# First gather stage of a graph network in four groups of 32 partitions, turned by VectorE instead of TensorE

## The chip, the cores and the metric

One core of a Trainium2 chip runs the whole kernel. The metric is the device time of one execution in microseconds (us), lower is better. The kernel before took 5912.57 us (median of 3 runs, 5907.83 to 5919.14). Engines: TensorE (PE in the profile, its weight loads PEld), VectorE (DVE), ScalarE (ACT), GpSimd (POOL), SyncE (SP, which only issues DMAs here).

## What is computed

Two graph layers over 12500 nodes of 64 channels and 212500 edges that are sorted by their target `dst`; the kernel pads the edges to 212992 (EP).

```python
h = relu(layernorm(x))                                     # stage 1
x = x + segment_max(relu([h[dst], h[src]-h[dst]] @ W1 + b1) @ W2 + b2, dst)   # stages 1 to 3
h = relu(layernorm(x))                                     # stage 3
m = relu(batchnorm([h[src], edge_attr] @ W1a + b1a))       # stages 4 and 5
x = x + mlp_b([h, segment_sum(m @ W2a + b2a, dst)])        # stages 5 and 6
```

The layer of the first gather stage is split: stage 1 makes two tables per node, `recv_table` (what a target brings) and `send_table` (what a source brings), so that an edge's hidden vector is the relu of one row of each.

## The kernel before

The program is six phases, written out without loops, with all engines meeting between them.

Stage 1 (lines 238 to 643) makes the masks, finds each node's first edge, makes the two tables, fills `recv_edges` (one 64-channel row per edge in device memory) with a very low floor (52 DMAs of 1 MB on SP), and then GpSimd scatters each node's receive row to the row of its first edge, 100 indirect DMAs. The source indices are loaded by ScalarE's queue at the very start (lines 458 to 463) and turned at the end by TensorE, with VectorE copying (L637 to L642), into `src_cols`: one column of 128 indices for each gather.

Stage 2 (lines 648 to 799) is the first gather stage. The edges are cut into two halves of 64 partitions each. A step handles one block of 512 edges of either half; there are 208 steps (`HB`). In a step

- GpSimd issues 8 indirect DMAs (L711), each fetching 128 rows of `send_table` into `send_in`, which has room for 4 steps (U = 4); ahead of them it waits for `send_turned`, which says that the step 4 before has been read;
- SP loads the block of `recv_edges` and the mask, and stores the result rows;
- TensorE turns the receive rows (4 transposes, L738), spreads the mask over the partitions by a product (L740), turns the sent rows (4 transposes, L743), multiplies by W2 (L723) and turns the maxima back into rows (4 transposes, L731);
- ScalarE copies the mask out of PSUM (L754), does the relu (L765) and copies the turned-back rows (L760);
- VectorE runs along the edges with two scans, one that carries each target's receive row over its edges (`fill`, L788) and one that takes the running maximum of the messages (`maximum`, L780), and adds the sent rows between them (`join`, L795).

Each engine's order is fixed by `pipeline(engine, steps, unroll, [(lag, part), ...])`: in every round the listed parts run in order, a part with lag n for the step n rounds back. TensorE: message (lag 1), turn_back (2), turn_in (0); VectorE: maximum (1), fill (0), join (0).

Stage 3 (lines 801 to 891) gathers each node's maximum (100 indirect DMAs, L844), joins it with the running maximum at the cut between the two halves (`with_mid`, L874 and L876), adds the bias, normalizes and stores `norm_table`. Stage 4 (to line 1096) is the second gather stage, which also issues 1664 indirect DMAs (L978), with the indices in the same `src_cols`. Stages 5 and 6 do the running sum, the last products and the output.

Of the kernel before, what the change touches and what calls it, by code (L numbers as in the profile page):

```python
# [20 lines left out]
P = 128  # L21
# [70 lines left out]
def gnn_kernel(nc, x, src, dst, edge_attr, W1, b1, W2, b2, W1a, b1a, g1a, be1a, W2a, b2a,  # L92
# [14 lines left out]
    HB = NBLK // 2  # L107
    MID = HB * BLK
# [10 lines left out]
    assert FULL_NI < NI <= 128 and REST > 0 and NBLK % 8 == 0 and HB % 4 == 0  # L119
# [30 lines left out]
    with stack:  # L150
# [24 lines left out]
        spans_mid = tensor(stack, "spans_mid", [P, NI])  # L175
        chunks_needed = tensor(stack, "chunks_needed", [1, NI], I32)
        mids = tensor(stack, "mids", [P, 2], I32)
        sel2 = tensor(stack, "sel2", [2, P], BF16)
# [8 lines left out]
        src_cols = node_sums[:, src_at:src_at + NBLK * J].bitcast(I32).rearrange("p (k j) -> p k j", j=J)  # L187
        spare_at = src_at + NBLK * J
        assert NI * P >= 2 * NI * C and NI * HID >= spare_at + 4 * BLK + CO + NI
# [38 lines left out]
        with ExitStack() as s1:  # L228
# [12 lines left out]
            src_rows = tensor(s1, "src_rows", [P, 4, BLK], I32)  # L241
            src_rows_f = node_sums[:, spare_at:spare_at + 4 * BLK].rearrange("p (g c) -> p g c", c=BLK)
            floor_tile = node_sums[:, spare_at + 4 * BLK:spare_at + 4 * BLK + CO]
            smaller = tensor(s1, "smaller", [P, NS, GRP], BF16)
            signs = tensor(s1, "signs", [P, NS, NGRP], BF16)
            node_m = node_sums[:, spare_at + 4 * BLK + CO:spare_at + 4 * BLK + CO + NI]
# [12 lines left out]
            end_piece, over_mid = tensor(s1, "end_piece", [1, NI]), tensor(s1, "over_mid", [1, NI])  # L259
            fills_needed = tensor(s1, "fills_needed", [1, NI // 2], I32)  # L260
            degree, skip, last_edge, spans = (tensor(s1, n, [P, NI]) for n in ("degree", "skip", "last_edge", "spans"))
            second = tensor(s1, "second", [P, NI])
            mids_f = tensor(s1, "mids_f", [P, 2])
# [12 lines left out]
            ps_src = ps_first[:, 1, :].rearrange("p (j q) -> p j q", j=J)  # L276
# [8 lines left out]
            src_f_made, src_turned, src_made = (sem(n) for n in ("src_f_made", "src_turned", "src_made"))  # L285
# [21 lines left out]
            def _(sp):  # L307
# [29 lines left out]
                for s in range(2):  # L337
                    sp.wait_ge(floor_out[s], 16 * (FILLS // 2))
                    sp.sem_inc(filled, 1)
                sp.wait_ge(masks_made, 2)  # L340
# [5 lines left out]
                sp.dma_start(recv_edges[1:2, :], mid_row[0:1, :]).then_inc(mid_out, 16)  # L346
# [4 lines left out]
            def _(pool):  # L351
                nc.gpsimd.iota(node_i[:, :], [[P, NI]], base=0, channel_multiplier=1).then_inc(nodes_numbered, 1)
                nc.gpsimd.memset(nodes[:, FULL_NI:NI, :], 0.0).then_inc(nodes_padded, 1)
                nc.gpsimd.memset(src_rows[:, 3, :], 0).then_inc(src_padded, 1)
                nc.gpsimd.memset(ident[:, :], 0.0).then_inc(consts, 1)
                nc.gpsimd.memset(sel2[:, :], 1.0).then_inc(consts, 1)
                pool.wait_ge(consts, 2)
# [152 lines left out]
            def _(dve):  # L510
# [75 lines left out]
                def to_row(result, edges, add):  # L586

                    once.link(nc.vector.tensor_scalar(second[:, :], edges, MID - 0.5, float(1 - 2 * MID), ALU.is_gt, ALU.mult))
                    if add is not None:
                        once.link(nc.vector.tensor_tensor(second[:, :], second[:, :], add[:, :], ALU.add))  # L590
# [812 lines left out]
```

## Time and profile before

| | us |
|---|---|
| median of 3 runs | 5912.57 |
| the profiled execution | 5950.78 |
| its span, first to last instruction | 5949.0 |
| stage 1 | 352 |
| stage 2, until GpSimd's last gather has been issued | 2356 |
| stage 2, its tail | 30 |
| stage 3 | 165 |
| stage 4 | 2397 |
| stages 5 and 6 | 649 |

Busy shares of the span: TensorE 42%, VectorE 34%, ScalarE 23%, GpSimd 60%; the 16 DMA engines move 117 GB/s in the mean. The profile's times come from one execution that was recorded; register, branch, semaphore and DMA-issuing instructions don't count as busy, except that GpSimd's indirect DMAs are shown as its work. "issue" as a releaser means that the engine waited for nothing that the profile shows; "remote" stands where the profile gives no engine's or DMA's record as what ended the wait. PEclk is the granted TensorE clock as a share of 2.4 GHz, so 0.50 is 1.2 GHz.

### The profile page before, as it was taken

To read this page: it belongs to the slowest core of one execution; us is meant where nothing else is said; L and a number is where in the kernel's file an instruction comes from. 1 tells how busy PE (TensorE), PEld (TensorE's weight loads), DVE (VectorE), ACT (ScalarE), POOL (GpSimd) and SP (SyncE) were. 2 spreads that over 40 slices of the span, in tenths; PEclk is the share of its full clock that TensorE was granted. 3 is DMA by queue.
4 is the path that set the end of the run, shared out by engine and by line. 5 is a ranking of instruction groups with operands and counts; after the bars stand their busy time and mean duration, and the time that the engine had idled before them with its cause. 6 is when DMAs were issued, how large, how long until landed. Compare 5 with 4: busy or idle time off the path is not lost. (4 is left out here: it accounts for less than half of the span.)

```text
span 5949.0 us, 31647 instructions
## 1 busy us (share of the span) xinstructions
PE 2498.3 (42%) x8675; PEld 1492.5 (25%) x8675; DVE 2042.3 (34%) x2739; ACT 1385.9 (23%) x2486; POOL 3562.3 (60%) x3776
## 2 busy tenths in 40 slices
PE   2114444444434444442144443444344434447766
PEld 1002222222222222221022222222222222225545
DVE  5212222222222222224322222222222222259995
ACT  6101111111111111111011111111111111138884
POOL 5566666666666666666566666666666666621112
PEclk9975556566666666665566665666666566668897
DMA  9512222222222222222233333333333333359993
GB/s 361 151 40 70 69 69 73 66 70 72 69 68 71 70 69 73 66 73 52 51 87 98 87 97 87 97 96 93 94 86 98 87 97 87 97 199 418 424 421 130
DMA packets 351116, 696.71 MB, mean 117 GB/s; under 512 B 133445, under 2 KB 190543, under 8 KB 304247
## 3 DMA queue, kind: packets, MB, share of 16 engines
q1 hardware_dynamic: 204908, 558.27, 25.5%
q0 software_dynamic: 119328, 128.91, 10.8%
q10 hardware_dynamic: 26706, 7.50, 0.6%
q8 instruction: 73, 1.20, 0.1%
q14 instruction: 101, 0.83, 0.0%
HBM read 349.70 MB, written 344.74 MB: 117 GB/s over the span
## 5 line engine op out<-in xcount | busy, mean ns | idle before, releaser
L978 POOL DMA_INDIRECT pairs<-norm_table,node_sums x1664 | 1569.9, 943 | 821.3 <-issue 476.2
L711 POOL DMA_INDIRECT send_in<-send_table,node_sums x1664 | 1569.9, 943 | 786.3 <-issue 481.7
L998 PE MATMUL ps_hid<-pairs_t,w1a 128*128 128x512 f32 x832 | 673.4, 904 | 1152.5 <-issue 664.2
L723 PE MATMUL ps_msg<-hidden,w_twice 128*128 128x512 f32 x416 | 421.6, 1116 | 1343.2 <-ACT hidden L765 863.3
L1082 DVE TENSOR_SCALAR hid<-ps_hid,vec 128x512 f32<-128x512 f32 x416 | 311.7, 749 | 1759.4 <-remote 996.4
L1030 ACT COPY pairs_t<-ps_pairs 128x512 f32<-128x512 f32 x416 | 243.6, 586 | 1610.6 <-DMA recv_edges<-node_sums 1283.3
L788 DVE TENSOR_TENSOR_SCAN filled<-mask,filled,ps_recv 128x512 f32<-128x512 f32 x208 | 266.2, 1280 | 903.1 <-ACT mask L754 731.8
L754 ACT COPY mask<-ps_mask 128x512 f32<-128x512 f32 x208 | 121.7, 585 | 1650.7 <-remote 900.3
L1215 DVE TENSOR_TENSOR_SCAN total<-ps_mask,total,hid 128x1024 f32<-128x1024 f32 x208 | 488.8, 2350 | 49.0 <-PE ps_mask L1165 25.4
L998 PEld LDWEIGHTS ps_hid<-pairs_t,w1a 128*128 128x128 f32 x832 | 179.0, 267 | 1230.1 <-issue 710.6
L780 DVE TENSOR_TENSOR_SCAN maxima<-mask,maxima,ps_msg 128x512 f32<-128x512 f32 x208 | 266.2, 1280 | 590.8 <-PE ps_msg L723 295.5
L991 PE MATMUL ps_pairs<-ident,pairs 128*128 128x128 f32 x1664 | 357.8, 356 | 237.5 <-ACT pairs L1035 145.1
L723 PEld LDWEIGHTS ps_msg<-hidden,w_twice 128*128 128x128 f32 x416 | 101.0, 302 | 1404.3 <-ACT hidden L765 895.0
L991 PEld LDWEIGHTS ps_pairs<-ident,pairs 128*128 128x128 f32 x1664 | 288.4, 190 | 534.0 <-issue 338.0
L1151 POOL DMA_INDIRECT node_sums<-hid_edges,end_idx x100 | 94.3, 943 | 485.6 <-SPq L1136 478.9
L1174 PE MATMUL ps_back<-ident,total 128*128 128x128 f32 x1664 | 273.3, 315 | 159.8 <-DVE total L1215 102.5
L1174 PEld LDWEIGHTS ps_back<-ident,total 128*128 128x128 f32 x1664 | 239.0, 202 | 252.9 <-DVE total L1215 156.8
L1085 DVE BATCH_NORM_STATS2 stats<-hid 128x6 f32<-128x512 f32 x416 | 288.3, 693 | 14.3
L1188 ACT ACTIVATE hid<-hid,shift,gain 128x1024 f32<-128x1024 f32 x208 | 257.9, 1241 | 84.6 <-DMA hid<-hid_edges 84.5
L738 PE MATMUL ps_recv<-ident,recv_in 128*128 128x128 f32 x832 | 207.3, 400 | 147.0 <-DMA mask_in<-same_max 147.0
L765 ACT ACTIVATE hidden<-joined 128x512 f32<-128x512 f32 x208 | 130.8, 629 | 534.2 <-issue 298.1
L731 PEld LDWEIGHTS ps_back<-ident,maxima 128*128 128x128 f32 x832 | 183.7, 229 | 230.7 <-issue 229.8
(174 smaller groups left out, 2958.8 us busy)
## 6 DMA issues: line engine op xcount, KB each, us to landing
hid_edges<-hid SPq DMA_DIRECT2D x104, 1024.0 KB
hid<-hid_edges SPq DMA_DIRECT2D x104, 1024.0 KB
hid_edges<-rows SPq DMA_DIRECT2D x104, 1024.0 KB
recv_edges<-node_sums SPq DMA_DIRECT2D x52, 1024.0 KB
recv_in<-recv_edges SPq DMA_DIRECT2D x208, 256.0 KB
max_edges<-max_rows SPq DMA_DIRECT2D x208, 256.0 KB
edge_in<-in_edge_attr_dram SPq DMA_DIRECT2D x415, 128.0 KB
send_in<-send_table,node_sums POOLq DMA_INDIRECT x1664
```

The source lines that it names most:

```text
L711: pool.indirect_dma_start(out=send_in[:, s, j, t, :], out_offset=None, in_=send_table, in_offset=bass.IndirectOffsetOnAxis(ap=src_cols[:, ...
L723: nc.tensor.matmul(ps_msg[:, :], w2_twice[:, :], hidden[:, s % 2, :], start=True, stop=True).then_inc(msg_done, 1)
L780: nc.vector.tensor_tensor_scan(maxima[:, s % 2, :], mask[:, s % 2, :], ps_msg[:, :], maxima[:, 1 - s % 2, BLK - 1:BLK], ALU.min, ALU.max). ...
L788: nc.vector.tensor_tensor_scan(filled[:, s % 2, :], mask[:, s % 2, :], ps_recv[s % 2][:, :], filled[:, 1 - s % 2, BLK - 1:BLK], ALU.min, A ...
L978: pool.indirect_dma_start(out=pairs[:, s, j, 0:C], out_offset=None, in_=norm_table, in_offset=bass.IndirectOffsetOnAxis(ap=src_cols[:, k, ...
L991: mm = nc.tensor.transpose(ps_pairs[s % 2][:, j::J], pairs[:, s, j, :], ident[:, :])
L998: nc.tensor.matmul(ps_hid[s % 2][:, :], w1a[:, :], pairs_t[:, s % 2, :], start=True, stop=True).then_inc(multiplied, 1)
L1082: nc.vector.tensor_scalar(part, ps_hid[s % 2][:, :], vec[:, 0:1], None, ALU.add).then_inc(hid_made, 1)
L1085: nc.vector.bn_stats(stats[:, bass.ds(k, 1), :].rearrange("p a q -> p (a q)"), part[:, 0:valid]).then_inc(stats_made, 1)
L1174: mm = nc.tensor.transpose(ps_back[h][:, j * P:(j + 1) * P], total[:, s % 2, h * (JS // 2) + j::JS], ident[:, :])
L1188: nc.scalar.activation(part, part, ACT.Relu, bias=shift[:, 0:1], scale=gain[:, 0:1]).then_inc(relu_done, 1)
L1215: nc.vector.tensor_tensor_scan(total[:, s % 2, part], ps_mask[h][:, :], hid[:, s % HR, part], before, ALU.mult, ALU.add).then_inc(sum_done, 1)
```

## The change

Stage 2 runs in four groups of 32 partitions (`EQ = EP // 4`), each with the 64 channels of an edge as two bands of 32. A step handles a block of 512 edges of each quarter, so there are 104 steps (`QB`), each of 16 gathers of 128 rows. `send_in` again has room for 4 steps. VectorE's 32x32 transposes turn the receive rows and the sent rows, 128x1024 elements at a time, into PSUM (`recv_t`, `send_t`), and turn the maxima back into `max_rows` in SBUF; TensorE only multiplies by W2, in four products of 512 columns a step (2 bands in, 2 bands out); ScalarE only does the relu. The mask comes by DMAs that spread each row over 32 partitions. The scans run once per band. Loads and stores are 4 DMAs each instead of 1.

Stage 1 gives the floor's tile and a new tile to the source indices. SP loads them when the floor's DMAs have all ended, 11 DMAs ahead of the mask stores, and VectorE turns them in 14 transposes at the end of stage 1. VectorE waits for the floor's end before it clears the end of one of these tiles; that wait stands ahead of the operations which make the scatter's indices. The scatter's rows follow the order within a block that the 32x32 transposes need (`to_row`), and the scatter takes the node columns in order. Stage 3 joins the maxima at three cuts instead of one (4 more VectorE operations per step, ahead of the wait for the gathered rows).

```diff
...
-    HB = NBLK // 2
-    MID = HB * BLK
+    EQ = EP // 4
+    QB = EQ // BLK
+    W = 32
+    JQ = BLK // W
+    BANDS = C // W
...
@@ stage 1, SyncE, behind the floor's DMAs
+                sp.wait_ge(src_padded, 3)
...
+                for q in range(4):
+                    sp.dma_start(src_rows[q * W:(q + 1) * W, 0:KH - 1, :], src_v[q]).then_inc(src_in, 16)
+                    sp.dma_start(src_rows[q * W:q * W + W - 1, KH - 1, :], last_v[q]).then_inc(src_in, 16)
...
+                sp.dma_start(quarter_rows[0:P - 1, :], src[0:(P - 1) * IPP].rearrange("(p c) -> p c", c=IPP)).then_inc(src_in, 16)
...
@@ stage 1, VectorE
+                for s in range(2):
+                    dve.wait_ge(floor_out[s], 16 * (FILLS // 2))
+                nc.vector.memset(quarter_rows[3 * W:P, E - (P - 1) * IPP:IPP], 0).then_inc(src_padded, 1)
...
-                for g in range(4):
-                    nc.vector.tensor_copy(src_rows_f[:, g, :], src_rows[:, g, :]).then_inc(src_f_made, 1)
...
+                nc.vector.transpose(src_quarters.rearrange("p b a -> p (b a)").bitcast(F32), quarter_rows[:, :].bitcast(F32)).then_inc(src_made, 1)
+                for k in range(KH):
+                    nc.vector.transpose(src_cols[:, k, :, :].bitcast(F32),
+                                        src_rows[:, k, :].bitcast(F32).rearrange("p (w j) -> p j w", j=J)).then_inc(src_made, 1)
...
@@ stage 2, SyncE
+                    at_least(sp, recv_turned, k - U + 1)
+                    for q in range(4):
+                        sp.dma_start(recv_in[q * W:(q + 1) * W, s, :], recv_v[q, k]).then_inc(recv_got[s], 16)
+                    at_least(sp, max_done, 2 * (k - U + 1))
+                    for q in range(4):
+                        sp.dma_start(mask[q * W:(q + 1) * W, s, :], mask_v[q, k].partition_broadcast(W)).then_inc(mask_got[s], 16)
...
+                pipeline(sp, QB, U, [(3, store), (0, load)])
...
@@ stage 2, GpSimd
-                    at_least_apart(pool, send_turned, k - U + 1, pool_passed)
...
+                    at_least(pool, send_turned, k - U + 1)
+                    for j in range(JQ):
+                        m = k * JQ + j
+                        pool.indirect_dma_start(out=send_in[:, s, j * C:(j + 1) * C], out_offset=None, in_=send_table,
+                                                in_offset=bass.IndirectOffsetOnAxis(ap=src_quarters[:, m % IDX_A, m // IDX_A:m // IDX_A + 1], axis=0)
+                                                ).then_inc(gathered[s], 16)
...
@@ stage 2, TensorE
-                pipeline(pe, HB, U, [(1, message), (2, turn_back), (0, turn_in)])
...
+                    at_least(pe, max_done, 2 * (k - M + 1))
+                    for d in range(BANDS):
+                        for b in range(BANDS):
+                            mm = nc.tensor.matmul(ps_msg[k % M][:, d, :], w2_quarters[:, b, d, :], hidden[:, s % 2, b, :],
+                                                  start=b == 0, stop=b == BANDS - 1)
+                    mm.then_inc(msg_done, 1)
...
@@ stage 2, ScalarE
-                pipeline(act, HB, U, [(2, copy_mask), (4, rows_out), (2, relu)])
...
+                pipeline(act, QB, U, [(0, relu)])
...
@@ stage 2, VectorE
+                def fill(r, s):
+                    k = r * U + s
+                    at_least(dve, recv_got[s], 64 * (r + 1))
+                    at_least(dve, fill_done, 2 * k)
+                    nc.vector.transpose(by_band(recv_t[:, :, :]), by_row(recv_in[:, s, :])).then_inc(recv_turned, 1)
...
+                    for b in range(BANDS):
+                        nc.vector.tensor_tensor_scan(filled[:, s % 2, b, :], mask[:, s, :], recv_t[:, b, :],
+                                                     filled[:, 1 - s % 2, b, BLK - 1:BLK], ALU.min, ALU.max).then_inc(fill_done, 1)
+
+                def join(r, s):
+                    k = r * U + s
+                    at_least(dve, gathered[s], 16 * JQ * (r + 1))
+                    at_least(dve, join_done, k)
+                    nc.vector.transpose(by_band(send_t[:, :, :]), by_row(send_in[:, s, :])).then_inc(send_turned, 1)
...
+                    nc.vector.tensor_tensor(joined[:, s % 2, :, :], filled[:, s % 2, :, :], send_t[:, :, :], ALU.add).then_inc(join_done, 1)
...
                 def maximum(r, s):
                     k = r * U + s
                     at_least(dve, msg_done, k + 1)
...
+                    nc.vector.transpose(max_rows[:, s, :].rearrange("p (j b w) -> p j b w", b=BANDS, w=W),
+                                        maxima[:, s % 2, :, :].rearrange("p b (j w) -> p j b w", w=W)).then_inc(rows_made, 1)
 
-                pipeline(dve, HB, U, [(1, maximum), (0, fill), (0, join)])
+                pipeline(dve, QB, U, [(0, fill), (0, join), (1, maximum)])
...
@@ stage 3, VectorE, per step
+                    for b in range(3):
+                        part = with_mid[:, :, :] if b == 0 else at_mid[:, b - 1, :, :]
+                        join_chain.inc(nc.vector.tensor_tensor(part, mid_max[:, b, :].unsqueeze(1).broadcast_to([P, NB, C]),
+                                                               spans_mid[:, b, cols].unsqueeze(2).broadcast_to([P, NB, C]), ALU.add))
+                    join_chain.wait()
+                    for b in range(2):
+                        join_chain.link(nc.vector.tensor_tensor(with_mid[:, :, :], with_mid[:, :, :], at_mid[:, b, :, :], ALU.max))
                     at_least(dve, max_got[s], 16 * NB * (r + 1))
...
```

## Rows read from the trace of the kernel before

**Rows 1.** Busy time by stretch: PE, PEld, DVE, ACT, POOL; clock, DMA share, GB/s.

```profile
352.00:2708.40 2356.40, 1002.91 (x3066) 583.71 (x3067) 664.63 (x616) 348.07 (x613) 1570.00 (x1665) 0.62 0.26 69
2708.40:2738.00 29.60, 17.63 (x55) 10.23 (x53) 11.03 (x10) 6.28 (x11) 0.04 (x1) 0.62 0.24 60
2903.00:5300.00 2397.00, 980.82 (x2813) 525.39 (x2813) 609.06 (x841) 430.96 (x1142) 1569.86 (x1664) 0.62 0.32 92
```

**Rows 2.** Groups of instructions, stage 2: count, busy us, mean ns, idle before.

```profile
L711 POOL DMA_INDIRECT send_in<-send_table,node_sums x1664 | 1569.9, 943 | 786.3 <-issue 481.7 <-remote 304.6
L723 PE MATMUL ps_msg<-hidden,w_twice 128*128 128x512 f32 x416 | 421.6, 1116 | 1343.2 <-ACT hidden L765 863.3 <-issue 479.9
L788 DVE TENSOR_TENSOR_SCAN filled<-mask,filled,ps_recv 128x512 f32<-128x512 f32 x208 | 266.2, 1280 | 903.1 <-ACT mask L754 731.8 <-issue 171.3
L795 DVE TENSOR_TENSOR joined<-filled,ps_send 128x512 f32<-128x512 f32 x208 | 143.2, 688 | 211.5 <-remote 156.6 <-issue 39.6 <-DVE filled L788 0.9
L765 ACT ACTIVATE hidden<-joined 128x512 f32<-128x512 f32 x208 | 130.8, 629 | 534.2 <-issue 298.1 <-DVE joined L795 236.1
```

**Rows 3.** Waits in stage 2: us in total, times, longest.

```profile
ACT mask L754 <- remote: 900.3, 68, 21.4
POOL send_in L711 <- remote: 304.6, 88, 9.4
```

**Rows 4.** Timeline around a pause in stage 2: start, duration, instruction, idle before.

```profile
1044.49 0.60 PE L740 MATMUL ps_mask<-mask_in,sel 2*128 2x512 bf16 x1
1051.19 0.95 POOL L711 DMA_INDIRECT send_in<-send_table,node_sums  x1 [0.30 <-issue]
1056.25 0.59 ACT L754 COPY mask<-ps_mask 128x512 f32<-128x512 f32 x1 [15.53 <-remote]
1056.55 0.94 POOL L711 DMA_INDIRECT send_in<-send_table,node_sums  x1 [4.42 <-remote]
```

**Rows 5.** Timeline at stage 2's start: the first step's last gather, its reader.

```profile
361.37 0.94 POOL L711 DMA_INDIRECT send_in<-send_table,node_sums  x1 [0.30 <-issue]
363.87 0.71 PEld L743 LDWEIGHTS ps_send<-ident,send_in 128*128 128x128 f32 x4 [6.33 <-DMA send_in<-send_table,node_sums]
```

**Rows 6.** Timeline at the first scatters of stage 1, VectorE beside GpSimd.

```profile
202.10 1.68 DVE L637 CAST node_sums<-src_rows 128x512 f32<-128x512 int32 x4
202.84 1.14 POOL L392 DMA_INDIRECT recv_edges<-hid,start_idx  x1 [0.30 <-issue]
204.01 0.69 DVE L641 CAST node_sums<-ps_first 128x512 int32<-128x512 f32 x1 [0.23 <-PE ps_first L447]
204.29 0.98 POOL L392 DMA_INDIRECT recv_edges<-hid,start_idx  x1 [0.30 <-issue]
```

**Rows 7.** Groups of instructions, stage 3.

```profile
L844 POOL DMA_INDIRECT max_in<-max_edges,node_idx x100 | 104.1, 1041 | 33.0 <-issue 27.0 <-DVE with_mid L876 4.1 <-POOL node_idx L840 1.8
L874 DVE TENSOR_TENSOR with_mid<-mid_max,spans_mid 128x640 f32<-128x640 f32 x10 | 8.2, 823 | 48.4 <-DMA max_in<-max_edges,node_idx 42.5 <-issue 5.9
L200 DVE TENSOR_TENSOR small<-stats 128x10 f32<-128x10 f32 x10 | 1.8, 176 | 2.5 <-remote 1.8 <-DVE stats L196 0.5
```

**Rows 8.** Timeline of stage 3: one gather beside VectorE's join.

```profile
2796.33 0.82 DVE L878 TENSOR_TENSOR with_mid<-with_mid,b_all 128x640 f32<-128x640 f32 x1
2796.56 1.41 POOL L844 DMA_INDIRECT max_in<-max_edges,node_idx  x1 [0.30 <-DVE with_mid L876]
```

**Rows 9.** Timeline at the end of stage 2: last copy, next work.

```profile
2734.24 0.58 ACT L760 COPY max_rows<-ps_back 128x512 f32<-128x512 f32 x1 [1.06 <-PE ps_back L731]
2737.97 0.19 POOL L840 COPY node_idx<-end_row 128x10 int32<-128x10 int32 x1 [29.62 <-POOLq L167]
```

**Rows 10.** Timeline of stage 1: floor and mask store, GpSimd's last gather.

```profile
27.84 147.65 SPq L334 DMA_DIRECT2D recv_edges<-node_sums  x52
194.95 0.32 SPq L341 DMA_DIRECT2D same_sum<-m  x1
340.70 0.99 POOL L397 DMA_INDIRECT mid_row<-recv_table,mids  x1 [0.30 <-issue]
```

More of the change, by code:

```diff
@@ L440, in _ @@
                 nc.tensor.matmul(ps_shifted, shift_wrap[:, :], start_f[:, 1:NI + 1], start=False, stop=True).then_inc(starts_shifted, 1)
-                for g in range(4):
-                    rows = min(P, NBLK - g * P)
-                    pe.wait_ge(src_f_made, g + 1)
-                    at_least(pe, src_made, g)
-                    for j in range(J):
-                        mm = nc.tensor.transpose(ps_src[:, j, 0:rows], src_rows_f[0:rows, g, j::J], ident[0:rows, 0:rows])
-                    mm.then_inc(src_turned, 1)
             @block.scalar
             def _(act):
-                act.dma_start(mids[:, :], dst[MID - 1:MID + 1].partition_broadcast(P)).then_inc(mid_in, 16)
+                for b in range(3):
+                    at = (b + 1) * EQ
+                    act.dma_start(mids[:, b, :], dst[at - 1:at + 1].partition_broadcast(P)).then_inc(mid_in, 16)
+                act.wait_ge(src_padded, 2)
+                with nc.allow_non_contiguous_dma(reason="one element per partition"):
+                    act.dma_start(mid_idx[0:3, :], dst[1:3 * EQ + 1].rearrange("(b e) -> b e", b=3)[:, EQ - 1:EQ]).then_inc(mid_in, 16)
                 for h in range(2):
@@ L659, in gnn_kernel @@
[L659 to L666 removed]
+            M = 2
+            TILE = JQ * C
@@ new lines, in parts @@
+            def parts(at, n):
+                return hid2[:, at * TILE:(at + n) * TILE].rearrange("p (u f) -> p u f", u=n)
+            recv_in, send_in, max_rows = parts(0, U), parts(U, U), parts(2 * U, U)
+            assert NI * P >= 3 * U * TILE
+            mask = tensor(s2, "mask", [P, U, BLK], BF16)
+            filled = tensor(s2, "filled", [P, 2, BANDS, BLK])
+            joined = tensor(s2, "joined", [P, 2, BANDS, BLK])
+            hidden = tensor(s2, "hidden", [P, 2, BANDS, BLK])
+            maxima = tensor(s2, "maxima", [P, 2, BANDS, BLK])
@@ L721, in message @@
                     at_least(pe, hidden_done, k + 1)
-                    at_least(pe, max_done, k)
-                    nc.tensor.matmul(ps_msg[:, :], w2_twice[:, :], hidden[:, s % 2, :], start=True, stop=True).then_inc(msg_done, 1)
-                def turn_back(r, s):
-                    k = r * U + s
-                    if k == HB - 1:
-                        at_least(pe, max_done, k + 1)
-                    at_least(pe, rows_made, k - 1)
-                    for j in range(J):
-                        mm = nc.tensor.transpose(ps_back[s % 2][:, j, :], maxima[:, s % 2, j::J], ident[:, :])
-                    mm.then_inc(back_turned, 1)
```

263 lines of the change are left out of this document (110 added, 153 removed).

## Prediction

> **What bounds the kernel now.** I read the busy time by stretch first. From 352 us on, GpSimd is busy for 1570 us in the 2356 us of stage 2, more than any other engine, and the DMA engines are at 0.26 [rows 1]; stage 4 looks the same, and it is not touched beyond the layout of its index columns. The groups of stage 2 then say what GpSimd's work is: 1664 gathers of 0.943 us, with 786.3 us idle ahead of them, of which 481.7 us is "issue" and 304.6 us "remote" [rows 2]. The 304.6 us fall on 88 gathers [rows 3], so the other 1576 have 481.7/1576 = 0.306 us each. That is the fixed pace of a gather, 0.943 + 0.306 = 1.249 us, and 1664 of them would take 2078 us. What stage 2 takes beyond it is the 88 real pauses: 304.6 - 88 x 0.306 = 278 us.
>
> The timeline of one pause says what GpSimd waits for. It stops after 1051.19 us and goes on at 1056.55 us; what it needs is `send_turned`, TensorE's word that the step 4 before has been read. ScalarE waits at the same time for TensorE's mask product: recorded at 1044.49 us for 0.60 us, its copy starts only at 1056.25 us [rows 4]. Such late answers from TensorE hold ScalarE's mask copy 68 times, for 900.3 us [rows 3]. So the consumers in stage 2 run in bursts, behind answers of TensorE that come late, and GpSimd has used up its 4 steps (32 gathers, 40 us) when one comes. Why TensorE's answers are late the profile doesn't show; the forecast only needs that they are TensorE's.
>
> **The change, part by part.**
>
> Gathers: 104 steps x 16 = 1664, as before, of 128 rows each: no work is saved. GpSimd now waits for VectorE's turn of the sent rows instead of TensorE's, and the 4 steps of room hold 64 gathers, 80 us. VectorE's work per step, from rows: a scan of 512 columns is 1.28 us and the addition of 512 columns 0.688 us [rows 2], four scans 5.1 us, the addition of 1024 columns about 1.3 us. A 32x32 turn isn't in this trace. The nearest row is the cast of 512 columns out of PSUM, 0.69 us [rows 6]; by the slope of 512 columns in 0.69 us, of which some 0.17 us is fixed (the 10-column addition, 0.176 us [rows 7]), 1024 columns are 1.2 us. From below, the SBUF casts of 512 columns take 1.68/4 = 0.42 us [rows 6], so 0.7 us for 1024; from above, a turn done block by block at the price of a small operation takes 32 x 0.176 = 5.6 us. I take 1.2 us, since the width and the PSUM side are like the first row's. Three turns are 3.6 us, and VectorE's step is 10.0 us against GpSimd's 16 x 1.249 = 20.0 us. No row has the turn itself; the Trainium skill (VectorE: DVE Perf Modes, The three transpose paths) gives 311 ns for 128x128 bf16, and by the same slope an estimate of 1.2 us for 1024 columns, which would leave the sum as it is.
>
> TensorE: 12 transposes and the mask product go, and one product of 512 columns per step becomes four. A product is two records, 1116 ns each in the mean [rows 2]; at the lower clock, which the granted 0.62 of this stretch [rows 1] leans to, I take 2.1 us, so 8.4 us per step of 20 us. Its answer is still awaited by VectorE (`maximum`, behind `fill` and `join` of the next step). What queues behind that wait is the next `fill` and `join`, hence `send_turned`. If every answer came 11 us late, two steps would take about 2 x 10 + 11 us, 15.5 us each, still under 20 us; at 20 us late in each step VectorE's order would reach GpSimd's pace. The longest seen is 21.4 us, the mean 900.3/68 = 13 us, once in about three steps of the old kind [rows 3]. So the 278 us go whole: **-278 us**.
>
> Loads and stores: 12 DMAs per step instead of 3 per half as long a step, on a queue with nothing else to do; the bytes are the same but for the spread mask (128 KB per step), under a DMA share of 0.26 [rows 1]. Nothing, hidden by the 80 us of room.
>
> Tail of stage 2: now 29.6 us from the last gather to the next stage [rows 1], since TensorE's bursts leave four steps to drain. After: landing 363.87 - 362.31 = 1.6 us [rows 5], turn and addition 2.5, relu about 1.1 (0.629 us for 512 columns [rows 2]), four products 8.4, two scans 2.6, turn 1.2, four store issues instead of one 1.0, and from the last copy's end to the next stage 2737.97 - 2734.82 = 3.2 us [rows 9]: 21.6 us. **-8 us**, between -12 and +10 if TensorE's answer is late by one usual pause. GpSimd's clearing of the larger W2 tile ahead of the first gather: +0.3 us.
>
> Stage 1: GpSimd's last gather there ends at 341.7 us, long after the floor's last DMA is issued at 175.5 us and the mask store at 194.95 us, which follows VectorE's mask operation [rows 10]. VectorE's new wait for the floor stands in front of the scatter's indices, so everything of the scatter queues behind it; but the store at 194.95 us comes later than the floor's end on the same queue, so the wait is over before VectorE arrives. Its 15 small operations to the scatter's indices replace 17, and one clearing is added. The 11 source loads and the 14 turns lie under 100 scatters that last until 340 us; the 4 loads less at the start free some DMA time. 0 us, between -2 and +7 (14 turns that each slow a scatter by 0.47 us, see below).
>
> Stage 3: 4 more additions and maxima of 640 columns per step, each 0.82 us [rows 7], ahead of the wait for the gathers. VectorE has idle time there (48.4 us in 10 steps), so they are hidden from the order; but a gather beside such an operation, with both inputs in SBUF, takes 1.41 instead of 0.94 us [rows 8]. The 100 gathers lose 104.1 - 94.3 = 9.8 us [rows 7] beside 5 such operations per step; 4 more at the same share cost 7.8 us, and the last step, which VectorE paces, 4 x 0.86 = 3.4 us less the 0.8 us that now lie before the wait. **+10 us**, between 0 and +20.
>
> Sum: -278 - 8 + 0.3 + 0 + 10 = -276 us. The profiled execution of 5950.8 us (span 5949.0) would become 5675 us. The median of the runs, 5912.6 us, lies 38 us below the profiled one; the same difference from it gives **5637 us**.
>
> **The rivals.**
>
> A, VectorE's turns slow the gathers. For: the one-input SBUF cast of stage 1 lies beside a scatter of 1.14 us, which usually takes 0.98 us, so 0.16 us [rows 6], and two-input operations cost 0.47 us [rows 8]. Against: the scans and additions of stage 2, with one input in PSUM, lie beside gathers that stay at 0.943 us in the mean [rows 2]. If all three turns cost that, 312 x 0.16 to 312 x 0.47 = 50 to 147 us are given back: 5687 to 5784 us. If only the turn from SBUF to SBUF does, 17 to 49 us. The Trainium skill (SBUF — State Buffer, Who interferes with whom) counts two SBUF inputs and the two-port modes of copies, casts and scalar operations as what blocks GpSimd; a turn is in neither list, and by that rule stage 2 keeps 1.249 us per gather while stage 3's additions do cost.
>
> B, the wait moves. TensorE's late answers now hold `maximum`, and with it the next turn. From 20 us late in every step on, GpSimd pauses again; at 25 us, the longest TensorE itself is kept, a step takes 22.5 us, stage 2 104 x 22.5 = 2340 us, and the time stays at about 5912 - 16 - 8 + 10 = 5900 us. Against it: 13 us in the mean, one in three.
>
> C, VectorE becomes the bound, and the kernel gets slower. A step without the turns costs 6.4 us, so from (20.0 - 6.4)/3 = 4.5 us per turn VectorE sets the pace, and from (22.65 - 6.4)/3 = 5.4 us the stage is longer than before. A turn done in 32 blocks at 0.2 us each is 6.4 us: 25.6 us per step, 2662 us, 306 us more than now, 6220 us. Against it: every 512-column row of VectorE here goes by columns, not by pieces.
>
> **How the numbers follow.** The forecast has 0.70, A 0.15, B 0.08, C 0.07. About 0.2% (12 us) is what a measurement can tell from no change. Faster by more: 0.70 + 0.15 and a little of B, 0.86; within 0.2%: half of B, 0.05; slower: C and the rest of B, 0.09. The forecast's own range is 5605 to 5670 us (the tail and stages 1 and 3 at their ends, and up to 15 us by which an unprofiled run may have less to lose). With A up to near its upper end, 5605 to 5770 us leaves out about 2 in 10.
>
> **What would show it.** Right: in stage 2, GpSimd's gathers at 0.94 us with 0.30 us between them and no "remote" pauses, about 2080 us from first to last; VectorE's turns at about 1.2 us; TensorE busy some 8 us per 20 us at a granted clock near 0.5; a tail near 22 us. Wrong: gathers above 1.0 us beside turns (A); pauses of GpSimd that end with VectorE while VectorE waits for the product (B); turns above 4.5 us and VectorE busy throughout (C); a stage 1 that ends later than 352 us.

## The result, and the profile after

The changed kernel takes 5887.6 us (5883.4 to 5893.0), the kernel before 5909.6 us (5905.1 to 5919.1), six runs of each: 0.9961 of it, with a 95% interval of 0.995 to 0.9972. That is 22 us gained, where 276 us were forecast. The profiled execution of the changed kernel took 5883.4 us, its span is 5881.6 us. Busy time by stretch, in the columns of [rows 1]; the first two are stage 2, cut at the first slow gather, then its tail, stage 3 and stage 4:

```profile
343.80:552.40 208.60, 56.81 (x77) 22.20 (x78) 94.55 (x79) 10.56 (x10) 157.71 (x167) 0.69 0.34 82
552.40:2646.90 2094.50, 550.34 (x748) 212.93 (x747) 902.72 (x746) 98.24 (x93) 1590.98 (x1497) 0.61 0.32 76
2646.90:2678.50 31.60, 5.17 (x8) 2.07 (x8) 9.79 (x8) 1.06 (x1) 0.19 (x1) 0.61 0.14 34
2678.50:2853.80 175.30, 0.00 (x0) 0.00 (x0) 120.23 (x372) 15.99 (x31) 128.75 (x109) 0.50 0.18 38
2853.80:5201.30 2347.50, 989.93 (x2780) 527.56 (x2780) 585.78 (x819) 426.11 (x1130) 1570.49 (x1664) 0.62 0.32 92
```

Stage 2 is 2303.1 us long, against 2356.4 us [rows 1] (2337.8 us in a profile taken beside it, see e15 below). Its first 167 gathers come every 208.6/167 = 1.249 us, the forecast pace. The other 1497 come every 2094.5/1497 = 1.399 us. GpSimd's only wait in the stage, and the groups:

```profile
POOL hid L721 <- issue: 554.5, 1664, 0.9
```

```profile
L721 POOL DMA_INDIRECT hid<-send_table,node_sums x1664 | 1748.7, 1051 | 554.5 <-issue 554.5
L775 DVE STREAM_TRANSPOSE send_t<-hid 128x1024 f32<-128x1024 f32 x103 | 129.7, 1259 | 1262.4 <-DMA hid<-send_table,node_sums 1262.4
L790 DVE STREAM_TRANSPOSE hid<-maxima 128x1024 f32<-128x1024 f32 x102 | 127.0, 1245 | 3.5
L763 DVE STREAM_TRANSPOSE recv_t<-hid 128x1024 f32<-128x1024 f32 x104 | 126.7, 1219 | 10.5 <-DMA hid<-recv_edges 10.5
```

The pauses are gone: nothing is "remote" any more, where it was 304.6 us [rows 3]. But a gather takes 1051 ns in the mean instead of 943 [rows 2], which is 179 us more, and the idle time behind "issue" grew from 481.7 to 554.5 us. The turns cost what was forecast, 1.22 to 1.26 us, and VectorE waits for the gathers 1262 us in all. The timeline of a fast step, and then of a slow one:

```profile
504.92 1.26 DVE L775 STREAM_TRANSPOSE send_t<-hid 128x1024 f32<-128x1024 f32 x1 [10.15 <-DMA hid<-send_table,node_sums]
504.96 0.94 POOL L721 DMA_INDIRECT hid<-send_table,node_sums  x1 [0.30 <-issue]
506.21 0.94 POOL L721 DMA_INDIRECT hid<-send_table,node_sums  x1 [0.30 <-issue]
...
587.76 1.26 DVE L775 STREAM_TRANSPOSE send_t<-hid 128x1024 f32<-128x1024 f32 x1 [12.33 <-DMA hid<-send_table,node_sums]
587.96 1.10 POOL L721 DMA_INDIRECT hid<-send_table,node_sums  x1 [0.30 <-issue]
592.72 1.24 POOL L721 DMA_INDIRECT hid<-send_table,node_sums  x1 [0.86 <-issue]
599.86 1.09 POOL L721 DMA_INDIRECT hid<-send_table,node_sums  x1 [0.30 <-issue]
```

The same work of VectorE lies beside both. The slow gathers go on at 599.86 us, when VectorE, TensorE and ScalarE have nothing to do. One step of 16 gathers now takes 22.40 us, over and over. The end of stage 2, and stage 3:

```profile
2645.93 0.94 POOL L721 DMA_INDIRECT hid<-send_table,node_sums  x1 [0.30 <-issue]
2652.14 5.17 PE L735 MATMUL ps_msg<-hidden,w_quarters 128*128 128x512 f32 x8 [16.15 <-ACT hidden L748]
2669.51 2.45 DVE L786 TENSOR_TENSOR_SCAN maxima<-mask,maxima,ps_msg 128x512 f32<-128x512 bf16 x2 [14.87 <-DMA entries<-dst_groups,group_idx]
...
2718.13 0.82 DVE L873 TENSOR_TENSOR with_mid<-mid_max,spans_mid 128x640 f32<-128x640 f32 x1
2718.33 2.90 POOL L843 DMA_INDIRECT max_in<-max_edges,node_idx  x1 [0.30 <-issue]
2718.87 1.55 DVE L873 TENSOR_TENSOR at_mid<-mid_max,spans_mid 128x640 f32<-128x640 f32 x2
2720.45 1.68 DVE L877 TENSOR_TENSOR with_mid<-with_mid,at_mid 128x640 f32<-128x640 f32 x2
```

TensorE's last product ends at 2657.31 us, the scan that needs it starts 12.2 us later: one late answer, and the tail is 31.6 us instead of 29.6 [rows 1]. (The releaser that the row names is inferred and long done.) In stage 3 one gather per step takes 2.90 us beside VectorE's three additions.

### The profile page after: what moved, and what is told of

The parts are those of the page before. It is cut to its first block and busy times, and to the rows that moved or that the text cites. A ratio compares the mean times of both kernels' runs of the same rounds, so it can differ in the third digit from the quotient of the medians.

```text
span 5881.6 us, 27215 instructions
## 1 busy us (share of the span) xinstructions
PE 2132.4 (36%) x6371; PEld 1168.9 (20%) x6371; DVE 2407.0 (41%) x3005; ACT 1147.2 (20%) x1966; POOL 3763.8 (64%) x3772
## 5 line engine op out<-in xcount | busy, mean ns | idle before, releaser
L721 POOL DMA_INDIRECT hid<-send_table,node_sums x1664 | 1748.7, 1051 | 554.5 <-issue 554.5
L735 PE MATMUL ps_msg<-hidden,w_quarters 128*128 128x512 f32 x832 | 612.3, 904 | 1858.5 <-ACT hidden L748 1171.7
L735 PEld LDWEIGHTS ps_msg<-hidden,w_quarters 128*128 128x128 f32 x832 | 237.2, 300 | 2233.0 <-ACT hidden L748 1231.7
L775 DVE STREAM_TRANSPOSE send_t<-hid 128x1024 f32<-128x1024 f32 x104 | 131.0, 1259 | 1274.6 <-DMA hid<-send_table,node_sums 1274.6
L748 ACT ACTIVATE hidden<-joined 128x1024 f32<-128x1024 f32 x104 | 109.9, 1056 | 2358.2 <-DMA entries<-dst_groups,group_idx 1236.4
L1177 PEld LDWEIGHTS ps_back<-ident,total 128*128 128x128 f32 x1664 | 262.1, 205 | 220.5 <-DVE total L1218 186.9
L786 DVE TENSOR_TENSOR_SCAN maxima<-mask,maxima,ps_msg 128x512 f32<-128x512 bf16 x208 | 254.3, 1265 | 14.9 <-DMA entries<-dst_groups,group_idx 14.9
L768 DVE TENSOR_TENSOR_SCAN filled<-mask,filled,recv_t 128x512 f32<-128x512 bf16 x208 | 254.9, 1267 | 9.4
L1198 ACT COPY rows<-ps_back 128x1024 f32<-128x1024 f32 x208 | 208.4, 1003 | 23.0 <-PE ps_back L1177 22.1
L1038 ACT COPY pairs<-edge_in 128x256 f32<-128x256 f32 x416 | 169.0, 406 | 8.3 <-DMA edge_in<-in_edge_attr_dram 6.5
```

Of the source, the lines that this page charges most:

```text
L721: pool.indirect_dma_start(out=send_in[:, s, j * C:(j + 1) * C], out_offset=None, in_=send_table, in_offset=bass.IndirectOffsetOnAxis(ap=sr ...
L735: mm = nc.tensor.matmul(ps_msg[k % M][:, d, :], w2_quarters[:, b, d, :], hidden[:, s % 2, b, :], start=b == 0, stop=b == BANDS - 1)
L768: nc.vector.tensor_tensor_scan(filled[:, s % 2, b, :], mask[:, s, :], recv_t[:, b, :], filled[:, 1 - s % 2, b, BLK - 1:BLK], ALU.min, ALU. ...
L786: nc.vector.tensor_tensor_scan(maxima[:, s % 2, b, :], mask[:, s, :], ps_msg[k % M][:, b, :], maxima[:, 1 - s % 2, b, BLK - 1:BLK], ALU.mi ...
L1177: mm = nc.tensor.transpose(ps_back[h][:, j * P:(j + 1) * P], total[:, s % 2, h * (JS // 2) + j::JS], ident[:, :])
```

## The experiments

### What slows the gathers

Four kernels took one suspect each away. Without consumers in stage 2:

```diff
-pipeline(dve, QB, U, [(0, fill), (0, join), (1, maximum)])
+pipeline(dve, QB, U, [(0, join)])   # waits as before, then four 16-column memsets that increment the semaphores
-pipeline(pe, QB, U, [(0, message)])
-pipeline(act, QB, U, [(0, relu)])
```

> Leaves out the work on the messages of stage 2: VectorE does four clearings of 16 columns per step in place of its turns, scans and additions, TensorE and ScalarE do nothing there; gathers, loads and stores are as in the changed kernel. In the changed kernel the gathers run at 0.944 us (1.249 us from one to the next) for ten steps and at 1.05 to 1.24 us (1.40 us) from about 565 us on. Theory V (VectorE's operations hold GpSimd back): all 1664 gathers at 0.944 us, first to last about 2078 us, the whole about 5660 us. Theory D (the loads and stores of SP's queue hold it back) or G (GpSimd slows by itself once it has run long enough without a pause): the slow gathers stay, about 2303 us from first to last, the whole about 5885 us.

```profile
L721 POOL DMA_INDIRECT hid<-send_table,node_sums x1664 | 1742.4, 1047 | 559.9 <-issue 559.9
```

Busy and idle time add up to 2302.3 us, against 2303.2 us in the changed kernel. So the slow gathers need no work of VectorE, TensorE or ScalarE beside them. Without the transfers:

```diff
-pipeline(sp, QB, U, [(3, store), (0, load)])
+pipeline(sp, U, U, [(3, store), (0, load)])
```

> Leaves out the loads of received rows and masks after the first four steps, and the stores after the first four; the stores are made up for in 16 large transfers at the end of stage 2. VectorE, TensorE and ScalarE work as in the changed kernel. Theory D (transfers): gathers at 0.944 us throughout, about 2078 us from first to last. Theory V (VectorE) or G (GpSimd by itself): slow gathers of 1.09 us from some step on, 2250 to 2310 us.

1742.8 + 560.1 = 2302.9 us: not the transfers either (the whole is longer by the stores at the stage's end). With f32 masks:

```diff
-nc.vector.tensor_tensor_scan(filled[...], mask[:, s, :], recv_t[...], ...)
+nc.vector.tensor_tensor_scan(filled[...], wide_mask[:, :], recv_t[...], ...)   # and so for maxima
```

> All four scans of a step read one constant f32 mask instead of the loaded bf16 masks (which are still loaded); the maxima are then wrong, the work is the same. Theory M (scans with a 2-byte operand are what holds GpSimd back, since the scans of the kernel before read f32 masks): gathers at 0.944 us throughout, about 2078 us, the whole about 5660 us. Any other theory: as the changed kernel, about 2303 us and 5885 us.

1750.9 + 552.6 = 2303.5 us: not the type of the masks. And with GpSimd held to the landing of its own step:

```diff
 at_least(pool, send_turned, k - U + 1)
+if k > 0:
+    pool.wait_ge(gathered[(k - 1) % U], 16 * JQ * ((k - 1) // U + 1))
```

> GpSimd waits before each step for the landing of its own step before, 1.5 us after the last issue, so that GpSimd and VectorE start their steps on the same signal. Theory P (what matters is how GpSimd's and VectorE's starts stand to each other; at a difference of up to 0.1 us the gathers stayed fast, at 0.2 us they were slow): the difference is now set by the signal in every step, gathers at 0.944 us, a step 20.0 + 1.2 = 21.2 us, 2205 us from first to last, the whole about 5790 us. Theory G (GpSimd slows for want of pauses): the same. Theory V without a phase, or D: slow gathers as before, 22.4 + 1.2 us per step, 2450 us, the whole about 6035 us.

```profile
L723 POOL DMA_INDIRECT hid<-send_table,node_sums x1664 | 1576.5, 947 | 727.4 <-issue 580.2 <-DMA hid<-send_table,node_sums 147.2
```

No theory had this: the first 1231 gathers stay at 0.943 us, with a wait ahead of each step they come every 1.379 us, then the first slow one comes, and the sum is 2303.9 us once more. So it is no phase between two engines but a rate. Whatever GpSimd saves early it gives back later.

### A bound on gathers, in both kernels

The kernel before, with VectorE answering each landed step by small clearings, as in e1:

> The kernel before, with its own gathers, loads and stores, but without its work on the messages of stage 2: VectorE answers each landed step of 8 gathers with four small clearings, TensorE and ScalarE do nothing there, so no answer of TensorE can be late. Theory L (1664 such gathers can't be issued faster than 1.400 us each for long, in any kernel; the pauses of the kernel before stood where this bound would have been): some 165 to 190 gathers at 1.249 us, then slow ones, 16 in 22.40 us, about 2302 us from first to last instead of 2355 us. Theory of the prediction (the pauses are TensorE's alone) and theory N (only the new layout has slow gathers): 1664 x 1.249 = 2078 us.

```profile
L711 POOL DMA_INDIRECT send_in<-send_table,node_sums x1664 | 1692.6, 1017 | 611.2 <-issue 611.2
```

1692.6 + 611.2 = 2303.8 us. The kernel before, with no answer of TensorE to wait for, can't do its gathers faster: theory L. Then the size of a gather, each time in the kernel of e1, without consumers:

```diff
-pool.indirect_dma_start(out=send_in[:, s, ...], ..., ap=src_quarters[:, ...])
+pool.indirect_dma_start(out=send_in[0:64, s, ...], ..., ap=src_quarters[0:64, ...])   # e6; 0:8 in e10
-out=send_in[:, s, j * C:(j + 1) * C], in_=send_table
+out=send_in[:, s, j * C:j * C + C // 2], in_=send_table.rearrange("n (h c) -> (n h) c", h=2)   # e7
```

> As the changed kernel without consumers in stage 2, and each gather takes 64 rows instead of 128 (the other half of the sent rows is not gathered). Theory R (the bound is on rows: 128 in 1.400 us, 10.9 ns each): 0.70 us per gather of 64 rows, below what GpSimd needs to issue one, so no slow gathers and at most 1664 x 1.249 = 2078 us from first to last, less by as much as the shorter instruction saves. Theory G (the bound is on gathers, whatever their rows): 1.400 us each again, about 2302 us.

> As the changed kernel without consumers in stage 2, and each gather takes 128 rows of 32 columns (128 bytes) instead of 64 (the other columns are not gathered). Theory B (the bound is on bytes or on the memory's answers): half the bytes, no slow gathers, 2078 us from first to last. Theories R and G (rows or gathers): slow gathers as before, 16 in 22.40 us, about 2302 us.

> As the changed kernel without consumers in stage 2, and each gather takes 8 rows instead of 128. If the bound is on gathers, whatever they move: 16 in 22.40 us again, about 2302 us from first to last, though each now moves a sixteenth. If it hangs on what a gather moves or on how many DMA engines share it (8 rows can occupy at most 8 of the 16), the slow gathers go or get weaker, and the stage takes between 1664 x 0.70 = 1165 us and 2078 us.

```profile
L721 POOL DMA_INDIRECT hid<-send_table,node_sums x1664 | 1692.6, 1017 | 608.9 <-issue 608.9
```

That is e10: 2301.5 us for a sixteenth of the data. e6 takes 2302.1, e7 2302.7 us. The bound is on gathers, not on rows or bytes. The timelines also give how far GpSimd is ahead of one gather per 1.400 us when the first slow gather starts (the backlog, below):

| kernel | us per gather at first | gathers until the first slow one | backlog then |
|---|---|---|---|
| changed kernel | 1.249 | 167 | 25.2 us |
| e1 | 1.249 | 179 | 26.8 us |
| e5, with one pause of 0.5 us | 1.251 | 180 | 26.3 us |
| e6, 64 rows | 1.205 | 132 | 25.7 us |
| e10, 8 rows | 1.156 | 111 | 27.0 us |

Some 25 to 27 us each time. 1664 x 1.400 = 2329.6 us, and the gathers of stage 2 take 2301.5 to 2303.9 us in all of the kernels above, 26 to 28 us less: the room is still in use at the end.

### TensorE's late answers and the backlog

```diff
 nc.scalar.activation(hidden[...], joined[...], ACT.Relu).then_inc(hidden_done, 1)
+at_least(act, msg_done, k + 1)
+nc.scalar.copy(pings[:, k, :], ident[:, 0:4])
```

> The changed kernel with one small copy more on ScalarE per step, which waits for TensorE's product of the same step and writes four columns that nobody reads: it shows when TensorE's answer arrives. Theory S (TensorE's answers wait in the same backlog that slows the gathers): the copy comes later behind the product from step to step, by about 2.4 us each, up to 20 us and more from the eleventh step on. Theory I (two separate things): the copy follows the product's end by 0.04 us, or by 9 to 17 us in single steps from the first steps on, as ScalarE's mask copy did in the kernel before. The time stays at about 5885 us in both.

Timeline of the first step and of one in the middle:

```profile
373.06 5.44 PE L736 MATMUL ps_msg<-hidden,w_quarters 128*128 128x512 f32 x8 [182.78 <-issue]
378.54 0.19 ACT L751 COPY pings<-ident 128x4 f32<-128x4 f32 x1 [5.62 <-issue]
...
1693.89 5.51 PE L736 MATMUL ps_msg<-hidden,w_quarters 128*128 128x512 f32 x8 [15.94 <-ACT hidden L749]
1714.63 0.19 ACT L751 COPY pings<-ident 128x4 f32<-128x4 f32 x1 [20.79 <-DMA entries<-dst_groups,group_idx]
```

The answer comes 378.54 - 378.50 = 0.04 us behind the product at first, 1714.63 - 1699.40 = 15.2 us later on. In between it grows step by step (1.2, 3.4, 6.6, 8.7, 10.9, 13.0, 14.9 us in steps 4 to 10), while TensorE's work per step stays the same. e13 is e4 with this copy:

> The kernel of e4_own_landing (GpSimd waits before each step for the landing of its own step before, so that a gather takes 1.38 us in the mean instead of 1.249) with the copy of e8_ping. In e8_ping the copy came 0.04 us behind TensorE's product in the first four steps, when GpSimd was up to some 13 us of gathers (at 1.400 us each) ahead, and then 2.2 us later with each step, up to 15 us from the eleventh step on. Theory S (the lateness is the backlog of the gathers beyond some 13 us): by the gathers' times of e4_own_landing the backlog reaches 13 us only at about gather 640 of 1664, so the copy follows the product by 0.04 us up to about step 40, and then comes later by some 0.17 us more per step, up to 10 to 15 us from step 80 on. If the lateness comes with TensorE's own work or with time in the stage: late from the fifth to eleventh step on, as in e8_ping.

```profile
804.95 5.92 PE L738 MATMUL ps_msg<-hidden,w_quarters 128*128 128x512 f32 x8 [15.25 <-issue]
810.90 0.19 ACT L753 COPY pings<-ident 128x4 f32<-128x4 f32 x1 [6.01 <-issue]
...
2111.45 6.31 PE L738 MATMUL ps_msg<-hidden,w_quarters 128*128 128x512 f32 x8 [16.78 <-ACT hidden L751]
2130.90 0.19 ACT L753 COPY pings<-ident 128x4 f32<-128x4 f32 x1 [19.50 <-DMA entries<-dst_groups,group_idx]
```

Still 0.04 us in step 20, 1.2 us in step 28, 6.3 in step 40, 11.1 in step 60, and 2130.90 - 2117.76 = 13.1 us near step 79. The backlog is worked out as 1.400 us x gathers less the time since the first one. From 12 to 13 us of it on, the lateness follows it in both kernels, 9 to 14 us below it, whatever the step: theory S, though the lateness stays under 16 us in e8, where 20 us and more were expected. In e13 it began earlier than expected (step 24 to 28, not 40), since the backlog did.

Both are forms of the changed kernel, and the kernel before doesn't fit in. There the same count, taken as 0 wherever GpSimd has fallen behind 1.400 us per gather, never exceeds 8.3 us in stage 2, and yet ScalarE's mask copies come up to 17 us behind TensorE's mask products. So what makes TensorE's answers late in the kernel before is not shown. e5 shows only what is left to win without them.

### Where the 22 us lie

e11 is the kernel before, once more:

> The kernel before once more, unchanged, for a second profiled execution: the first took 5950.8 us, 38 us above the median of the timed runs. If that difference lies in the stages with gathers, stages 2 and 4 take less than 2355 and 2364 us here, by about 10 to 20 us each, and the gain of the change in stage 2 is nearer to 30 us than to 53 us. If the stages take the same here, the difference lies elsewhere.

Here its stages took the same as in the first profile (2356.5 and 2364.0 us from first gather to last), and the execution too, 5949.8 us. The runs timed beside it had a median of 5959 us, some 50 us over the result above, while at other times on the same chip it had 5913 us. What follows compares runs made side by side only. e14 and e15 are the two kernels unchanged, side by side:

> The changed kernel once more, unchanged, beside e15_before_again in one session: stage 2's gathers 2302 to 2306 us from first to last, stage 3's 157 us, stage 4's between 2346 and 2366 us and the same as in the other kernel within 4 us.

> The kernel before, unchanged, in the session of e14_after_again: stage 2's gathers about 10 us less than stage 4's, 2338 to 2356 us from first to last; the two kernels' difference is the 32 to 50 us of stage 2, less the 16 to 20 us by which stage 3 is longer in the changed one.

Stretches of e15 (before): stage 2, its tail, stage 3, stage 4; then the same of e14 (changed).

```profile
347.40:2685.20 2337.80, 1007.00 (x3066) 586.62 (x3067) 664.47 (x614) 348.08 (x613) 1573.91 (x1664) 0.62 0.25 70
2685.20:2715.90 30.70, 17.42 (x55) 9.93 (x53) 11.02 (x10) 6.28 (x11) 0.20 (x2) 0.67 0.23 58
2715.90:2873.40 157.50, 0.00 (x0) 0.00 (x0) 89.67 (x332) 15.98 (x31) 108.92 (x110) 0.50 0.19 42
2873.40:5221.40 2348.00, 982.74 (x2781) 526.27 (x2782) 586.05 (x819) 426.45 (x1132) 1573.83 (x1664) 0.63 0.31 92
```

```profile
345.10:2648.10 2303.00, 614.48 (x824) 236.97 (x824) 997.33 (x824) 108.82 (x103) 1774.28 (x1664) 0.62 0.30 77
2648.10:2679.80 31.70, 5.88 (x8) 2.23 (x8) 9.79 (x8) 1.06 (x1) 0.19 (x1) 0.61 0.13 34
2679.80:2854.30 174.50, 0.00 (x0) 0.00 (x0) 120.32 (x372) 15.99 (x31) 127.90 (x109) 0.50 0.17 39
2854.30:5199.30 2345.00, 1010.27 (x2768) 536.75 (x2768) 582.99 (x815) 423.45 (x1125) 1573.64 (x1664) 0.61 0.31 92
```

Stage 1 -2.3, stage 2 -34.8, tail +1.0, stage 3 +17.0, stage 4 -3.0, the rest +3.8 (685.7 against 681.9 us): -18.3 us, the difference of the spans. The change wins 35 us in stage 2 and gives half of it back in stage 3. Most of the 35 us is the room, not the pace: the starts of the 1664 gathers spread over 2336.8 us in e15 and 2302.0 us in e14, where 1663 x 1.400 = 2328.2 us. The kernel before is 8.6 us over that, without a slow gather, and the changed kernel 26.2 us under it.

### Stage 3, and stage 4

```diff
-for b in range(3):
+for b in range(1):   # and no maximum of at_mid; join_chain has 4 links
```

> The changed kernel with one instead of three edges at the ends of the groups taken into account in stage 3, so that VectorE's two added additions and two added maxima per step are left out there (the rows of nodes that span the other two ends are then wrong). If these four operations are what made stage 3 longer (one gather of 2.90 us in each step, 16.1 us per step instead of 14.0): gathers of at most 1.5 us, 14 us per step, stage 3's 100 gathers in about 138 us instead of 157.7 us, the whole 20 us less, about 5867 us. If it is the backlog that stage 2 leaves: 157 us again.

```profile
L843 POOL DMA_INDIRECT max_in<-max_edges,node_idx x100 | 104.7, 1047 | 36.2 <-issue 29.6 <-DVE with_mid L879 6.1 <-POOL node_idx L839 0.5
```

The 2.90 us gathers are gone, the 100 gathers take 141 us, and stage 3 is 159.7 us long, near the 157.5 us of the kernel before: the four operations are the cause. With one input of each in PSUM:

```diff
-with_mid = tensor(s3, "with_mid", [P, NB, C])
+with_mid = banks(s3, "with_mid", [P, 1024])[:, 0:NB * C].rearrange("p (i c) -> p i c", c=C)
-nc.vector.tensor_tensor(part, mid_max[:, b, :]...
+nc.vector.tensor_tensor(part, mid_ps[:, b, :]...   # mid_ps: a copy of mid_max in PSUM
```

> The changed kernel, with all its operations, but in stage 3 the tile with_mid and a copy of mid_max lie in PSUM, so that each of VectorE's additions and maxima of 640 columns has at most one input in SBUF. Theory W (an operation with both inputs in SBUF holds GpSimd's gather, one with an input in PSUM does not, as beside the scans and additions of stage 2): no gather of 1.4 or 2.9 us in stage 3, all near 0.94 us, and the 100 gathers in 127 us (100 x 1.249 and the copies of indices) to 140 us (if VectorE's own 13 to 14 us per step are the bound then) instead of 157 us; the whole 17 to 30 us less than e17_after_again. Theory V (VectorE's own time makes stage 3 longer): 157 us again, no difference.

> The changed kernel, unchanged, timed in the session of e16_psum_mid: 0.995 to 0.998 of the kernel before, stage 3's gathers in 157 us.

```profile
L843 POOL DMA_INDIRECT max_in<-max_edges,node_idx x100 | 125.9, 1259 | 30.3 <-issue 27.4 <-POOL node_idx L839 2.9
L844 POOL DMA_INDIRECT max_in<-max_edges,node_idx x100 | 94.7, 947 | 47.3 <-issue 29.1 <-DVE with_mid L883 17.8 <-POOL node_idx L840 0.5
```

The first line is e17, the second e16. Of theory W the part on gathers holds: 947 ns each, against 1259 ns in the changed kernel beside it and 1041 in the kernel before [rows 7]. Its time doesn't: the gathers take 142 us from first to last instead of 157, GpSimd then waits 17.8 us for VectorE, and from the last gather to stage 4 it takes 28.4 instead of 17.0 us. Stage 3 is 172 instead of 175 us long, and the whole 5885.2 us (0.9953 of before, 0.9939 to 0.9966) against 5885.9 us in e17 (0.9958, 0.9945 to 0.9972), no difference that can be told. Last, a wider window in stage 4:

```diff
-at_least_apart(pool, turned, k - U + 1, pool_passed)   # U = 8 steps of 4 gathers
+at_least_apart(pool, turned, k - V + 1, pool_passed)   # V = 16, with pairs[:, k % V, ...]
```

> The changed kernel, and in stage 4 sixteen buffers of gathered rows instead of eight, so that GpSimd may run 64 gathers ahead of TensorE instead of 32; the gathers and all other work are the same. Theory L (the pauses of GpSimd in stage 4 are the same bound of 1.400 us per gather, made worse by a window that is too short for TensorE's late answers): the pauses go, slow gathers take their place, and the 1664 gathers take about 2302 us from first to last instead of 2347 us; the end of the stage can grow by one late answer, up to 15 us; the whole 30 to 45 us less, 5843 to 5858 us. Theory C (stage 4 is bound by its consumers, TensorE, ScalarE and VectorE in turn): 2347 us and 5887 us as before. Theory of the prediction (pauses alone cost time): 1664 x 1.249 = 2078 us, 5620 us.

```profile
L982 POOL DMA_INDIRECT pairs<-norm_table,node_sums x1664 | 1570.0, 944 | 810.0 <-issue 478.5 <-remote 303.2 <-POOLq L174 16.9
```

The pauses stay ("remote" 303.2 us), so theory L is refuted for stage 4. GpSimd still waits there for its consumers, and takes a little more than the bound (2362 us from first to last, where e12, run beside it, took 2366). That the consumers' own chain is what sets this is argued, not shown: no run takes them out of stage 4. Its end, from the last gather on, grew from 66.5 us in e12 to 84.2 us. It took 0.9937 of the kernel before (0.9923 to 0.995), as run beside e11; the changed kernel itself was not timed there.

## Why the prediction was wrong

- **The step that failed** is "That is the fixed pace of a gather ... 1664 of them would take 2078 us", and with it "So the 278 us go whole". 1.249 us is the pace of GpSimd while a backlog of 25 to 27 us fills. Then it is 1.400 us (e1, e5, e10), and 1664 gathers take 2303 us. Of the 278 us of pauses, 2303 - 2078 = 225 us could not be won by taking TensorE out of GpSimd's way (e5). What stage 2 took beyond the bound was 2337.8 - 2303.0 = 35 us, and that went. "Why TensorE's answers are late the profile doesn't show; the forecast only needs that they are TensorE's" left out the question that mattered: what GpSimd would do without them.
- **The 38 us** between the profiled execution and the median were carried over as if a profile cost them. The changed kernel's profiled execution took 5883.4 us, 4 us under its median, so they lie between groups of runs: e11 took 5949.8 us beside runs with a median of 5959.3 us, e15 5905.0 us beside one of 5904.2 us.
- **VectorE's turns and step**: 1.2 us forecast, 1.22 to 1.26 measured; 10.0 us per step forecast, 9.7 measured between 504.9 and 524.9 us. Near enough, and not what decides.
- **TensorE**: 8.4 us per step forecast, 5.2 to 6.4 us measured in the timelines. Oversized, off the path.
- **Loads, stores, spread masks** at nothing: right (e2).
- **Tail**: 21.6 us forecast, 31.6 measured; the late answer of TensorE that was named for the upper end came (12.2 us).
- **Stage 1**: 0 forecast, -2.3 us in e14 against e15. **Stage 3**: +10 forecast, +17.0 measured. The four operations are the cause (e12), and the term was too small. "A gather beside such an operation" was priced at +0.47 us, but operations in a row hold one gather for 2.90 us, +1.96 us in each step. Nor is that hold all of it: with the gathers freed the stage is only 3 us shorter (e16), as GpSimd and the end of the stage then wait for VectorE. How the 17 us divide between the two is open.
- **Rival A** has its sign, gathers above 1.0 us, but not its cause: with no turns at all they are as slow (e1). The rule that the prediction set beside it, the Trainium skill's on what blocks GpSimd (SBUF — State Buffer, Who interferes with whom), agrees with e16 against e17 in stage 3 (947 against 1259 ns per gather); that stage 2 keeps 1.249 us by it did not follow, since something else bounds the gathers there. **B** has the nearest number, 5900 us, by luck: TensorE's answers were 12 to 16 us late (e8), below the 20 us from which B acts, and GpSimd never waited for VectorE. **C** did not come.
- The rows of before held a warning. Stages 2 and 4 have 1664 gathers each, with quite different consumers, and from first to last these took 2355.7 and 2364.9 us, 1.416 and 1.421 us per gather, in both with GpSimd paused. No rival asked for a common cause.

## What to carry to other kernels

A pause behind a late answer is not yet time to be won: first ask what the engine would do without it, by a kernel in which nothing answers late. A regular pace read from stretches between pauses is the pace of a short run, and it need not hold for a long one; where two stages with other work reach the same rate, look for a shared bound. VectorE's operations with both inputs in SBUF hold a gather for as long as they follow each other, and one input in PSUM frees the gather (2.90 and 0.947 us); that is worth little where the stage then waits for VectorE (3 us).

## What the runs showed of the hardware

- Gathers by indirect DMA: 16 in 22.40 us for long, whether of 128, 64 or 8 rows, of 256 or 128 bytes, with some 25 to 27 us ahead allowed. The data of a step are there 1.5 us after its last gather in a fast step as in a slow one (in the changed kernel the gather ends at 503.41 and 586.25 us, VectorE's turn starts at 504.92 and 587.76 us), so the backlog is not in the data's way.
- Beside the gathers another engine can fall into the same interval. In stage 3 of e5, while that stage's own gathers come every 1.25 us, two of VectorE's statistics, which wait for nothing new, start 1.40 us apart. That the backlog holds them is argued from the interval alone:

```profile
2714.13 1.11 DVE L196 BATCH_NORM_STATS2 stats<-nodes 128x6 f32<-128x64 f32 x8 [0.42 <-issue]
2716.20 0.23 DVE L196 BATCH_NORM_STATS2 stats<-nodes 128x6 f32<-128x64 f32 x1 [0.96 <-issue]
2717.60 0.23 DVE L196 BATCH_NORM_STATS2 stats<-nodes 128x6 f32<-128x64 f32 x1 [1.17 <-issue]
```

- What bounds the gathers, no run shows. The Trainium skill (NOTIFIC — the notification-queue block, 7.1 Overflow: three behaviours, one of which stalls the engine) tells of a block that writes a record of what the engines do and presses back on them rather than lose one; by its section 10 (Constraints, capacities, measured rates) it holds on the order of 500 records. A rate per gather, a fixed room ahead and a late TensorE would fit. 27 us are 19 gathers, so it would be an estimated 26 records per gather. Against a count of all engines' records stands e1: VectorE, TensorE and ScalarE have 413 recorded instructions in its stage 2 where the changed kernel has 2575, and the rate is the same. The same section 10 says that a record costs its engine no time, and if the bound is of this kind, the runs here disagree with that. The bound would then belong to executions that are recorded, and every execution here was one; whether it acts in another, no run here shows.
- Open: why TensorE's answers are late in the kernel before, the first already 23 to 37 gathers into stage 2 (ScalarE's mask copy at 397.75 us, 17 us behind its product, at a backlog of 3 to 5 us), and what in stage 4 keeps the gathers just above the bound. The executions of one kernel differed by some 45 us from one group of runs to another, on one chip too; between the first profile of the kernel before and e15 most of it lies in stages 2 and 4. The cause of that is open too.
